# A 64-expert layer whose share rows are read with the repeat outermost

## The diff under test

Each chunk of 128 hidden features still holds two experts, but their features now alternate on the partitions: even ones belong to the first expert, odd ones to the second. The host arranges the columns of the gate and up weights and the rows of the down weights that way, outside the measured time. The DMA that reads a chunk's shares goes over the same two rows of 512 numbers, 64 times each, in the order "64 times two rows" where it was "each of two rows 64 times". The sizes and the number of all transfers and instructions are as before.

```diff
@@ routed_ffn, block.sync
                     rows = bass.AP(tensor=scratch.tensor, offset=scratch.offset + 2 * c * NB * P + g * 512,
-                                   ap=[[NB * P, 2], [0, E], [1, 512]])
+                                   ap=[[0, E], [NB * P, 2], [1, 512]])
                     sp.dma_start(share[:, i % CRING, :], rows).then_inc(landed[i % CRING], 16)
@@ kernel, weights of the stage, on the host
-        w["L1_ffn"][n] = np.concatenate([a["L1_ffn_We_" + n].transpose(1, 0, 2).reshape(P, -1), a["L1_ffn_Ws_" + n],
+        paired = a["L1_ffn_We_" + n].reshape(32, 2, P, 64).transpose(2, 0, 3, 1)
+        w["L1_ffn"][n] = np.concatenate([paired.reshape(P, -1), a["L1_ffn_Ws_" + n],
                                          np.zeros((P, 64), np.float32)], 1)
-    w["L1_ffn"]["down"] = chunks(np.concatenate([a["L1_ffn_We_down"].reshape(-1, P), a["L1_ffn_Ws_down"],
+    w["L1_ffn"]["down"] = chunks(np.concatenate([a["L1_ffn_We_down"].reshape(32, 2, 64, P).transpose(0, 2, 1, 3).reshape(-1, P), a["L1_ffn_Ws_down"],
                                                  np.zeros((64, P), np.float32)]))
```

## What the kernel has to compute

```python
def _L1_ffn_ref(hidden_states, gate_w, gate_bias, We_gate, We_up, We_down, Ws_gate, Ws_up, Ws_down):
    x = hidden_states.reshape(-1, h)
    tidx, tw = _gate(x, gate_w, gate_bias)          # 8 experts of 64, from the 4 best groups of 8
    w_dense = jnp.zeros((T, E), tw.dtype).at[jnp.arange(T)[:, None], tidx].add(tw)
    def body(acc, ws):
        wg, wu, wdn, cw = ws
        hmid = jax.nn.silu(x @ wg) * (x @ wu)
        return (acc + cw[:, None] * (hmid @ wdn), None)
    y, _ = jax.lax.scan(body, jnp.zeros_like(x), (We_gate, We_up, We_down, w_dense.T))
    shared = jax.nn.silu(hidden_states @ Ws_gate) * (hidden_states @ Ws_up) @ Ws_down
    return y.reshape(b, s, h) + shared
```

## Baseline

| what | value |
|---|---|
| median of the timed runs | 3681.84 us |
| profiled execution | 3686.63 us, span 3684.8 us |
| TensorE matmul busy | 3049.7 us (83%) |
| VectorE busy | 2144.1 us (58%) |
| ScalarE busy | 1259.1 us (34%) |
| GpSimd busy | 825.3 us (22%) |
| mean granted TensorE clock | 0.9 of full speed |
| DMA over the whole span | 70.16 MB, mean 19 GB/s |

### Profiler output for the unedited kernel

The page is one execution under the profiler, slowest core; times in us unless marked ns, Lnnn a source line. Parts: engine busy times, 40 slices in busy tenths (PEclk is TensorE's granted clock), DMA queues, the critical chain, the costliest instruction groups (busy, mean ns, idle before and its releaser), DMA issues. The chain is left out here.

```text
span 3684.8 us, 65566 instructions
## 1 busy us (share of the span) xinstructions
PE 3049.7 (83%) x23516; PEld 2190.1 (59%) x23532; DVE 2144.1 (58%) x5356; ACT 1259.1 (34%) x2530; POOL 825.3 (22%) x1184
## 2 busy tenths in 40 slices
PE   8586797899997666676589949988899888799998
PEld 6365564478774333333378839953499756555555
DVE  2376553489864323232256647829875456578885
ACT  3132233255442111111045525530144313365554
POOL 1365541000041000000000020016510154243432
PEclk9898898899998888888789969989999858899999
DMA  1100000000001111111100010000000000000000
GB/s 41 46 2 27 1 2 1 4 1 0 36 38 39 50 50 50 50 50 51 50 29 0 1 66 6 5 8 0 1 0 0 4 0 33 2 1 1 1 1 13
DMA packets 25326, 70.16 MB, mean 19 GB/s; under 512 B 1536, under 2 KB 6160, under 8 KB 23568
## 3 DMA queue, kind: packets, MB, share of 16 engines
q1 hardware_dynamic: 25104, 67.17, 4.9%
HBM read 65.57 MB, written 1.59 MB: 18 GB/s over the span
## 5 line engine op out<-in xcount | busy, mean ns | idle before, releaser
L1757 DVE TENSOR_TENSOR L1f_h<-L1f_h,L1f_share 128x512 f32<-128x512 f32 x128 | 88.6, 692 | 482.1 <-DMA L1f_share<-shares 482.1
L1619 PE MATMUL L1f_y<-weights,L1f_h 128*128 128x128 f32 x1056 | 187.3, 332 | 215.1 <-DVE L1f_h L1757 215.1
L1619 PEld LDWEIGHTS L1f_y<-weights,L1f_h 128*128 128x128 f32 x1056 | 159.6, 230 | 327.9 <-DVE L1f_h L1757 315.7
L1651 ACT ACTIVATE L1f_gate<-L1f_gate_ps 128x512 f32<-128x512 f32 x132 | 78.9, 597 | 514.6 <-PE L1f_gate_ps L1605 514.4
L2576 POOL TENSOR_TENSOR L3f_spots<-L3f_spots,L3f_value 128x256 bf16<-128x256 bf16 x256 | 168.8, 695 | 260.7 <-DVE L3f_spots L2734 260.7
L2688 ACT ACTIVATE L3f_expd<-L3f_A,L3f_offset 128x512 f32<-128x512 f32 x256 | 162.1, 684 | 136.1 <-PE L3f_A L2596 136.1
L2752 DVE SCALAR_TENSOR_TENSOR L3f_gated<-L3f_B,L3f_expd 128x1024 f32<-128x1024 f32 x128 | 156.6, 1224 | 66.9 <-ACT L3f_expd L2688 57.6
L1605 PE MATMUL L1f_gate_ps<-zT,weights 128*128 128x512 f32 x264 | 175.9, 756 | 0.0
L1607 PE MATMUL L1f_up_ps<-zT,weights 128*128 128x512 f32 x264 | 156.6, 679 | 1.3 <-DVE L1f_h L1746 1.1
L2596 PE MATMUL L3f_A<-weights,L3f_simsT 64*128 64x512 f32 x512 | 145.8, 644 | 6.3 <-ACT L3f_expd L2688 6.2
L2222 PE MATMUL L2f_values_up<-weights,L2f_values_src 128*128 128x512 f32 x256 | 128.0, 627 | 19.2 <-POOL L2f_values_src L2192 9.9
(11 more groups left out here) (678 smaller groups left out, 7642.4 us busy)
## 6 DMA issues: line engine op xcount, KB each, us to landing
L1f_share<-shares SPq DMA_DIRECT2D x128, 256.0 KB
weights<-in_w_L_ffn SPq DMA_DIRECT2D x1, 6432.0 KB, 18.2
weights<-in_w_L_ffn SPq DMA_DIRECT2D x1, 4644.0 KB, 13.8
weights<-in_w_L_ffn SPq DMA_DIRECT2D x1, 2837.0 KB, 10.8
weights<-in_w_L_attn SPq DMA_DIRECT2D x1, 2244.5 KB, 8.5
weights<-in_w_L_attn SPq DMA_DIRECT2D x1, 2112.0 KB, 8.1
weights<-in_w_L_ffn SPq DMA_DIRECT2D x1, 1996.0 KB, 7.6
weights<-in_w_L_xattn SPq DMA_DIRECT2D x1, 1890.0 KB, 7.7
```

Of the source, the lines that this page charges most:

```text
L1619: last = nc.tensor.matmul(Y[g % 2][:, part(j)], h[:, (n - LAG) % RING, part(j)], w["down"][:, part(c)], start=(c == 0 and j == 0), stop=(c ...
L1757: v.tensor_tensor(h[:, i % RING, :], h[:, i % RING, :], share[:, slot % CRING, :], ALU.mult).then_inc(h_ready, 1)
```

## Expected

TensorE was to bound the 64-expert layer: 121 steps of 1.72 us and 132 of 0.9 make 327, plus 8, ending near 1511 instead of 1860 us. Of 349 us, 19 kept back: gain 330, so 3352 us, range 3325 to 3420.

## Timing with the edit

| | before | after |
|---|---|---|
| median | 3681.28 us (3680.53 to 3683.6, four runs) | 3335.42 us (3324.08 to 3336.13, four runs) |
| span of the profiled execution | 3684.8 us | 3333.6 us |
| waiting of VectorE for the shares | 482.1 us, 128 times | 10.6 us, 5 times |
| last addition to `x` in the 64-expert layer starts at | 1859.6 us | 1508.8 us |
| matmul busy, share of the span | 83% | 88% |

The account below looks back on a forecast made before the run.

Parts of the forecast that it names:

- The loads leave the path that sets the end: 64-expert layer: with share loads spread over all 16 engines, they no longer set the end; before, VectorE waited 482.1 us.
- two engines carried the load: Share loads before: DMA share 0.13 to 0.14 at 50 GB/s read as two engines of 16, 5.2 us a load.
- The moved weights cost nothing: Reordered gate, up and down weights: no cost on the chip, since tiles, sizes and counts stay.
- Then TensorE is the limit: 64-expert layer after the change: TensorE sets the pace, 327 us of steps remaining from the first share product.
- 1.72 us for gate and up and 0.9 for y: TensorE's time per step at full clock: 1.72 us for gate and up, about 0.9 us for y's 8 matmuls.
- The bare sum: Layer's end before any reserve: 327 us of TensorE steps plus 8 us, ending near 1511 instead of 1860 us.
- 8 us were held for turning z and gating: 64-expert layer: 8 us added to the 327 us of TensorE steps for turning z and gating.
- A load takes 0.66 us on sixteen engines: Share load after the change: 0.66 us with all 16 engines at the same rate, instead of 5.2 us.
- The reserve of 19 us: Kept back from the 349 us gain for a clock under full speed at times and waits where groups change.
- The strongest objection: Share loads: 64 reads of one line crowd, load stays 5.3 us or just above, 3682 to about 3700 us; slower 0.03.
- The other half of the objection: Share loads: packets stay on two engines, time stays at 3682 us or rises to about 3700; chance of slower 0.03.

## Afterwards

### Why the prediction was right

**The main cause.** In the kernel before, each load of 256 KB that repeats two rows over 128 partitions ran on two of the sixteen DMA engines, because the outermost dimension of its source was 2. The loads came 5.3 us apart, and each of the 128 products with a share waited for its load. With the outermost dimension at 64 the load runs on sixteen engines, VectorE's wait for the shares fell from 482.1 to 10.6 us, and the kernel from 3681.28 to 3335.42 us. The packet counts show it: each engine that takes part in a load adds one small packet to the 128 of 2 KB. From before to after there are 27118 - 25326 = 1792 packets more, 14 for each of 128 loads, with the bytes unchanged. With the old layout and each load cut into two with an outermost dimension of 64, the same count gives 3840 more than before, and 3842 were seen. With an outermost dimension of 4 there were 256 more than before, 2 for each load, a DMA share of 0.26 in place of 0.13 and 100 GB/s in place of 50. The Trainium skill, page "DMA: Bandwidth & Descriptors", section "Why a DMA increments its semaphore by 16 and not by 1", says that the hardware generator takes the largest number of engines up to 16 that divides the slowest dimension of both access patterns; the 2, 4 and 16 engines seen here agree.

**"The loads leave the path that sets the end": right.** Between 1200 and 1500 us TensorE's matmuls are busy for 300.00 of 300.00 us, where they were busy for 209.88. That two engines carried the load was read beforehand from one number, the DMA share of 0.13, which is 2/16. The other, that 64 packets of 2 KB on an engine at 25 GB/s take 5.2 us, is no second proof: 25 GB/s is half of the measured 50, and 256 KB at 50 GB/s take 5.2 us on any number of engines. It says only that the loads ran back to back in a step of 5.3 us. The number of engines was settled by the packets after the change.

**"The moved weights cost nothing": right.** With the interleaved weights kept and only the order of the load put back (the shares then meet the wrong features, but no size or count changes), the kernel took 3684.64 us beside 3686.2 us for the kernel before on that chip (ratio 0.9993, 0.9983 to 1.0003). The other way round, with the old layout and the load cut into two DMAs, each with an outermost dimension of 64, it took 3333.97 us. So neither the interleaving nor two alternating lines is needed: the interleaving only makes it possible to write the load as one DMA with the long dimension outside.

**"Then TensorE is the limit", 1.72 us for gate and up and 0.9 for y: right.** The step is 2.61 us (0.86 + 0.86 + 0.89) for 2.62 forecast. The bare sum put the end of the layer at 1511 us; the last addition to `x` ends at 1509.5. That worked because TensorE's pace could be read in the first chunks of the same layer, at full clock, before the first load was waited for, instead of from means of the whole layer, which mix both clock levels (756 ns for a gate matmul before, 603 after). The last 1.5 us are partly luck, as two small terms offset each other: 8 us were held for turning z and gating, but from the first load on those matmuls were busy for at most 6.6 us (3.0 + 1.8 + 1.8), and at the low clock behind the first wait the step from the first y product to the second took 5.3 us in place of 2.6, which the sum did not have.

**"A load takes 0.66 us on sixteen engines": a term that was mis-sized, with next to no effect on the time.** While the loads crowd at the start, from 1175 to 1195 us, all sixteen engines show as busy and move 138 to 171 GB/s, on average 155: 262144 bytes at that rate are 1.7 us, 2.6 times the forecast. In the steady part the miss is smaller: between 1200 and 1500 us the DMA share is 0.31, which in a step of 2.61 us is at most 0.8 us of each engine's time for a load. The estimate scaled the rate of one engine, 25 GB/s, by sixteen. That rate held for two engines (50 GB/s) and for four (100 GB/s); with sixteen it was about 20 GB/s in the steady part (99 GB/s over 0.31 of sixteen engines) and 10 in the crowd. It mattered little because TensorE needs a load only every 2.61 us. It is seen only where loads are consumed faster than that: VectorE waited once more at the start (1.35 us), and in the last chunks, when only y products are left, three times (0.74, 1.12 and 0.40 us). TensorE's last twelve y products took 11.0 us where 12 times 0.89 are 10.7.

**The reserve of 19 us: not needed.** It was for a clock under full speed and for waits where groups change. From 1200 us to the end of the steady part the granted clock is 1.00, and no group change leaves a gap, since the next group's weights are stored and read well ahead (the store lands in a median of 3.3 us, against 14.3 before, when it was issued behind loads that came 5.3 us apart). With the reserve the forecast was 3352 us and a gain of 330; without it, 3333 us. Measured were 3335.42 us and 346.

**The strongest objection, that 64 reads of one line crowd each other: not borne out.** Reading 64 different lines instead of two, at the same size and count, left the time at 3335.08 us and the median landing at 3.6 us (3.5 with two lines). While the loads crowd, between 1175 and 1190 us, 64 lines moved 161 to 180 GB/s and two lines 138 to 163. Loads that read a single line 64 times moved 178 GB/s between 1185 and 1190 us, as much as those of 64 lines (180), so even this difference is not shown to come from the lines. The other half of the objection, that the packets stay on two engines, is answered by the 14 more packets of each load.

### What to carry to other kernels

When an engine waits for a DMA step after step, look at the DMA share before adding buffers: in these kernels a constant 0.13 (2 of 16) or 0.26 (4 of 16) went with an outermost dimension of 2 or 4 in the load's access pattern. Packets counted in two profiles confirm it. A long repeat put outermost, or one DMA for each row, gives the same data to sixteen engines; the layout of the weights could be adapted on the host with no change in the time on the chip. Take the pace of the engine that will be the next limit from a stretch in which it runs without waits, and check the tail, where that engine's step is shorter: with four engines the steady part hid the load's 2.6 us, and the last products alone lost most of 20 us (3354.24 us against 3335.42).

### What the runs showed of the hardware

- The rate of 2 KB packets out of DRAM into 128 partitions grew less than the number of engines: 50 GB/s with two engines and 100 with four, each busy all the time, but 138 to 171 while sixteen showed as busy at the start of the layer, under 11 GB/s an engine where the others had 25. A load issued between 1171 and 1196 us landed after a median of 7.3 us, over the whole layer after 3.5. In the steady part the same loads moved 99 GB/s at a DMA share of 0.31, about 20 GB/s for a busy engine. So the low rate belongs to the stretch in which the loads crowd. A single load of weights reached 362 GB/s (6432 KB in 18.2 us). Reading 64 lines or one line in place of two changed little (162 and 154 GB/s against 148 between 1180 and 1185 us). Whether it is the length of the packets, the small share of a load that each engine gets, or something else was not tried.
- TensorE's granted clock fell with its waiting and rose with its work. Before, at 70% busy between 1200 and 1500 us, it was 0.85 on average; after, at 100% busy, 1.00. After the only long wait left, 4.2 us before the first y product, the clock is 0.54 from 1175 to 1180 us (close to its lower level of 1.2 GHz), two gate passes start 0.86 us apart instead of 0.43, and it is at 1.00 again from 1185 us.
